# A graph-attention tower on one core: part of a histogram as signs on ScalarE, and destination scores summed in PSUM from bf16 one-hots

**Trace summary.** The page is one execution under the profiler, slowest core; times in us unless marked ns, Lnnn a source line. Parts: engine busy times, 40 slices in busy tenths (PEclk is TensorE's granted clock), DMA queues, the critical chain, the costliest instruction groups (busy, mean ns, idle before and its releaser), DMA issues. The chain is left out here.

```text
span 1153.9 us, 10813 instructions
## 1 busy us (share of the span) xinstructions
PE 474.1 (41%) x3583; PEld 376.4 (33%) x3583; DVE 680.3 (59%) x2435; ACT 131.0 (11%) x247; POOL 202.8 (18%) x213
## 2 busy tenths in 40 slices
PE   6963546337218896779863501010058300000000
PEld 6653546237215443468763301010037300000000
DVE  5999999478767865578692300000001599992087
ACT  2310000033011322300110200000013000000011
POOL 0000000000000000100000777767700000003621
PEclk9996676759656997776855655555556555555555
DMA  6000000100000000000001110001100000003001
GB/s 142 1 1 1 1 1 1 39 2 4 2 1 2 1 1 1 20 1 1 1 1 23 21 10 10 10 9 9 10 1 1 1 0 0 0 0 113 9 0 36
DMA packets 30498, 14.11 MB, mean 12 GB/s; under 512 B 25289, under 2 KB 30025, under 8 KB 30033
## 3 DMA queue, kind: packets, MB, share of 16 engines
q1 hardware_dynamic: 21376, 9.89, 3.3%
q0 software_dynamic: 6144, 2.37, 2.4%
q10 hardware_dynamic: 2904, 0.98, 0.5%
HBM read 8.51 MB, written 4.72 MB: 11 GB/s over the span
## 5 line engine op out<-in xcount | busy, mean ns | idle before, releaser
L1848 POOL DMA_INDIRECT gathered<-node_table,list_src_i x160 | 151.8, 949 | 53.7 <-issue 53.7
L1894 DVE TENSOR_TENSOR expert_out<-bank,e_b 128x512 f32<-128x512 f32 x16 | 11.1, 691 | 246.7 <-remote 149.7
L434 PE MATMUL bank<-dst_one_hot 128*128 128x128 bf16 x1024 | 73.9, 247 | 67.5 <-DVE dst_one_hot L497 67.5
L434 PEld LDWEIGHTS bank<-dst_one_hot 128*128 128x128 bf16 x1024 | 72.6, 114 | 69.2 <-DVE dst_one_hot L497 69.2
L1882 PE MATMUL bank<-e_w,segment_rows 128*128 128x64 f32 x256 | 47.4, 368 | 95.3 <-issue 52.9
L1882 PEld LDWEIGHTS bank<-e_w,segment_rows 128*128 128x128 f32 x256 | 46.1, 281 | 100.4 <-issue 56.2
L497 DVE TENSOR_SCALAR dst_one_hot<-dst_hi 128x256 bf16<-128x256 bf16 x512 | 75.1, 351 | 1.1 <-ACT edge_keys_then_tokens L379 1.0
L1869 PE MATMUL bank<-h_features,e_w 64*128 64x512 f32 x64 | 28.7, 938 | 113.3 <-ACT segment_rows L1908 92.1
L497 DVE TENSOR_SCALAR dst_one_hot<-dst_lo 128x256 bf16<-128x256 bf16 x512 | 74.2, 350 | 0.0
L1854 POOL DMA_INDIRECT node_rows<-segment_table,segment_end_i x32 | 30.2, 944 | 226.1 <-DMA segment_table<-segment_rows 216.7
L1869 PEld LDWEIGHTS bank<-h_features,e_w 64*128 64x128 f32 x64 | 13.6, 287 | 124.2 <-ACT segment_rows L1908 95.8
(11 more groups left out here) (407 smaller groups left out, 1100.1 us busy)
## 6 DMA issues: line engine op xcount, KB each, us to landing
segment_table<-segment_rows SPq DMA_DIRECT2D x1, 3072.0 KB, 8.7
gathered<-node_table,list_src_i POOLq DMA_INDIRECT x160
dst_one_hot<-in_L_ffn_edge_index SPq DMA_DIRECT2D x2, 1024.0 KB, 7.1
out_dram<-edge_keys_then_tokens SPq DMA_DIRECT2D x4, 256.0 KB, 3.6
images<-in_x SPq DMA_DIRECT2D x2, 441.0 KB
images<-in_x ACTq DMA_DIRECT2D x2, 441.0 KB
e_w<-in_L_ffn_W SPq DMA_DIRECT2D x6, 128.0 KB
node_rows<-segment_table,segment_end_i POOLq DMA_INDIRECT x32
```

The source lines that it names most:

```text
L434: ins = pe.matmul(G.bank[0][:, 0:P], hot[u][:, b, 0:64, i:i + PAIR], hot[u][:, b, 64:P, i:i + PAIR], start=False, stop=True, skip_group_ch ...
L1848: pool.indirect_dma_start(Gt[:, j, :], None, A["table"], bass.IndirectOffsetOnAxis(ap=G.src_i[:, j:j + 1], axis=0)).then_inc(gat, 16)
```

**Timings so far.**

| what | us |
|---|---|
| median of 3 runs | 1152.65 |
| lowest and highest of them | 1150.45, 1159.19 |
| the profiled execution, own time | 1155.74 |
| its span | 1153.9 |
| DVE busy in the span | 680.3 (59%) |
| PE busy | 474.1 (41%) |
| POOL busy | 202.8 (18%) |
| ACT busy | 131.0 (11%) |

**Task.**

```python
def _L1_ffn_ref(x, W_gat, att_src, att_dst, b_gat, ..., edge_index):   # x: 64 x 64 x 64, so M = 4096 nodes
    h = (x_flat @ W_gat).reshape(M, HEADS, NUM_EXPERTS)                # 4 heads x 4
    src = jnp.concatenate([edge_index[0], loops])                      # 262144 edges, and a loop for each node
    dst = jnp.concatenate([edge_index[1], loops])
    a_src = (h * att_src).sum(-1)
    a_dst = (h * att_dst).sum(-1)
    e = jax.nn.leaky_relu(a_src[src] + a_dst[dst], negative_slope=0.2)
    e_max = jax.ops.segment_max(e, dst, num_segments=M)
    ee = jnp.exp(e - e_max[dst])
    denom = jax.ops.segment_sum(ee, dst, num_segments=M)
    alpha = ee / (denom[dst] + 1e-16)
    agg = jax.ops.segment_sum(h[src] * alpha[:, :, None], dst, num_segments=M).reshape(M, 16) + b_gat
    scores = _layernorm(agg, ln_gamma, ln_beta).reshape(M, HEADS, NUM_EXPERTS).mean(1)
    ...
    for ei in range(NUM_EXPERTS):                                      # gated by the softmax of the top two scores
        hh = jax.nn.gelu(x @ W1[ei] + b1[ei], approximate=False)
        out = out + g[..., None] * (hh @ W2[ei] + b2[ei])
```

**Patch.** Three things are changed.

1. In the histogram, 24 of the 64 values of `lo` (40 to 63) are no longer one-hot rows of DVE. ACT writes in their place the sign of `lo - (v - 0.5)`, which is +1 or -1, into the same rows of the buffer (`signs_of`). The matmuls are the same; their column for v then holds (edges with lo >= v) minus (edges with lo < v). DVE undoes this once at the end: a count is half the difference of neighbouring columns, and the column past the last comes from the sum of the one-hot columns. PE now waits for both writers of a round, and round 1 has one waiting place with the later ones. The biases are made at the start from an iota of POOL.
2. In the graph stage, the node at each list place is compared with the 32 node numbers in bf16 (`at_node`, 8192 elements, laid out in pairs). The same 0/1 array gives the number of edges of each node, by seven additions of halves, and from it the ends of the runs (a scan from the last node to the first), and it serves as a factor for the destination's scores: for each node and head one multiply-add that keeps the sum in PSUM, in banks 4 and 5. Two copies bring it to `edge_dst`. The first layer of the experts gives up these two banks and is two steps deep, and the place of `layer2` in PE's order moves by one step.
3. The pass is written out once ahead of the loop (`one_pass(0, True)`), the loop runs over further passes inside a branch, and in the first pass the 16 `keep_experts` stand behind the destination's scores.

```diff
+SIGNS = 24
+HOTS = 64 - SIGNS
...
+                def signs_of(q):
+
+                    if q >= 2:
+                        act.wait_ge(used_s, q - 1)
+                    x = lo[:, q * W:(q + 1) * W].rearrange("p (b i) -> p b i", i=RUN)
+                    for k in range(SIGNS):
+                        ins = act.activation(hot[q % 2][:, :, 64 + HOTS + k, :], x, ACT.Sign, bias=edge[:, k:k + 1])
+                    ins.then_inc(signs_s, 1)
+
+                act.wait_ge(edge_s, 1)
+                act.wait_ge(float_s, 4)
                 for j in range(8):
+                    if j == 4:
+                        signs_of(0)
                     act.wait_ge(h_mm, j + 1)
                     act.activation(G.hT[:, :].rearrange("d (r j) -> d r j", j=8)[:, :, j],
                                    G.bank[1 + j % 7][:, 0:NTOK // 16], ACT.Identity, bias=bias[:, 0:1]
                                    ).then_inc(h_act, 1)
+                for q in range(1, NS):
+                    signs_of(q)
...
                 pe.wait_ge(hot_s, 1)
+                pe.wait_ge(signs_s, 1)
                 count(0)
                 for j in range(4, 8):
                     embed(j)
-                pe.wait_ge(hot_s, 2)
-                count(1)
-                for q in range(2, NS):
+                for q in range(1, NS):
                     pe.wait_ge(hot_s, q + 1)
+                    pe.wait_ge(signs_s, q + 1)
                     count(q % 2)
...
-                    for half_of, at in ((hi, 0), (lo, 64)):
+                    for half_of, at, values in ((hi, 0, 64), (lo, 64, HOTS)):
...
-                        for v in range(64):
+                        for v in range(values):
...
+                o.mark(dve.tensor_copy(by_lo[:, :, 0:HOTS], by_pair[:, :, 0:HOTS]))
+                o.mark(dve.tensor_copy(signs[:, :, 0:SIGNS], by_pair[:, :, HOTS:64]))
+                o.then(dve.tensor_reduce(by_hots[:, :], by_pair[:, :, 0:HOTS], AX_X, ALU.add))
+
+                o.then(dve.scalar_tensor_tensor(out=signs[:, :, SIGNS], in0=by_hots[:, :], scalar=-2.0,
+                                                in1=signs[:, :, 0], op0=ALU.mult, op1=ALU.subtract))
+                o.then(dve.tensor_tensor(by_lo[:, :, HOTS:64], signs[:, :, 0:SIGNS], signs[:, :, 1:SIGNS + 1],
+                                         ALU.subtract))
+                o.then(dve.tensor_scalar(by_lo[:, :, HOTS:64], by_lo[:, :, HOTS:64], 0.5, None, ALU.mult))
...
+        own_score = [G.bank[4 + i][:, :].rearrange("p (h n) -> p h n", h=2) for i in range(2)]
...
-                        if n >= 3:
-                            pe.wait_ge(gelu_s, 2 * (n - 3) + u + 1)
-                        pe.matmul(G.bank[2 * (n % 3) + u][:, :], W1[r, e, :], G.hT[r, g * TILE:(g + 1) * TILE], start=True,
+                        if n >= 2:
+                            pe.wait_ge(gelu_s, 2 * (n - 2) + u + 1)
+                        pe.matmul(G.bank[2 * (n % 2) + u][:, :], W1[r, e, :], G.hT[r, g * TILE:(g + 1) * TILE], start=True,
...
-                    if n % EXP1 == 2 and n > EXP1:
+                    if n % EXP1 == 1 and n > EXP1:
                         layer2(n // EXP1 - 1)
...
-                for n in range(2 * NT):
-                    keep_experts(dve, n)
...
-                with dve.Fori(0, n) as k:
+                def one_pass(k, first):
...
-                    f.then(dve.tensor_tensor(ge[:, :, :], G.sorted[:, :].unsqueeze(1).to_broadcast([P, NC, PART]),
-                                             thr[:, :].unsqueeze(2).to_broadcast([P, NC, PART]), ALU.is_ge))
-                    f.then(dve.tensor_reduce(endf[:, :], ge[:, :, :], AX_X, ALU.add))
...
+                    f.then(dve.tensor_copy(loc_b[:, :], loc[:, :]))
+                    f.then(dve.tensor_tensor(
+                        at_node[:, :, :].rearrange("p c (n i) -> p c n i", i=2),
+                        loc_b[:, :].rearrange("p (n i) -> p n i", i=2).unsqueeze(1).to_broadcast([P, NC, PART // 2, 2]),
+                        nodes[:, :, :].unsqueeze(2).to_broadcast([P, NC, PART // 2, 2]), ALU.is_equal))
+                    left = PART // 2
+                    f.then(dve.tensor_tensor(halves[:, :, :], at_node[:, :, 0:left], at_node[:, :, left:PART], ALU.add))
+                    while left > 2:
+                        left //= 2
+                        f.then(dve.tensor_tensor(halves[:, :, 0:left], halves[:, :, 0:left], halves[:, :, left:2 * left],
+                                                 ALU.add))
+                    f.then(dve.tensor_tensor(counted[:, :], halves[:, :, 0], halves[:, :, 1], ALU.add))
+                    f.mark(dve.tensor_scalar(have[:, :], counted[:, :], 0.0, None, ALU.is_gt))
+                    f.then(dve.tensor_tensor_scan(endf[:, ::-1], ones_c[:, :], counted[:, ::-1], 0.0, ALU.mult, ALU.add))
...
-                    f.then(dve.memset(AD[:, :, :], 0.0))
                     for c in range(NC):
-                        own_score = (Wt, MB)[c % 2]
                         for h in range(HEADS):
-                            f.mark(dve.tensor_scalar(own_score[:, h, :], loc[:, :], float(NC + c),
-                                                     G.tab[:, c, 20 + h:21 + h], ALU.is_equal, ALU.mult))
+                            to, score = own_score[h // 2][:, h % 2, :], G.tab[:, c, 20 + h:21 + h]
+                            if c == 0:
+                                f.mark(dve.tensor_scalar(to, at_node[:, c, :], score, None, ALU.mult))
+                            else:
+                                f.mark(dve.scalar_tensor_tensor(out=to, in0=at_node[:, c, :], scalar=score, in1=to,
+                                                                op0=ALU.mult, op1=ALU.add))
                         f.wait()
-                        f.mark(dve.tensor_tensor(AD[:, :, :], AD[:, :, :], own_score[:, :, :], ALU.add))
+                    for i in range(2):
+                        f.mark(dve.tensor_copy(AD[:, 2 * i:2 * i + 2, :], own_score[i]))
                     f.wait()
+                    if first:
+                        for i in range(2 * NT):
+                            keep_experts(dve, i)
...
+                one_pass(0, True)
+                with dve.If(n > 1):
+                    with dve.Fori(1, n) as k:
+                        one_pass(k, False)
```

More of the change, by code:

```diff
@@ L325, in tokens_and_counts @@
         zero = st.sb("zero_weights", [P, P], BF16)
+        edge_i = st.sb("sign_edges_i", [P, SIGNS], I32)
+        edge = st.sb("sign_edges", [P, SIGNS])
+        signs = st.sb("sign_sums", [P, PAIR, SIGNS + 1])
+        by_lo = st.sb("counts_by_lo", [P, PAIR, 64])
+        by_hots = st.sb("counts_of_one_hots", [P, PAIR])
+        edge_i_s, edge_s, signs_s = st.sem("sign_edges_int"), st.sem("sign_edges_ready"), st.sem("signs_made")
         par = st.sb("hi_parity", [P, PAIR, 2])
@@ L391, in _ @@
                                    ).then_inc(h_act, 1)
+                for q in range(1, NS):
+                    signs_of(q)
             @block.gpsimd
             def _(pool):
+                pool.iota(edge_i[:, :], [[1, SIGNS]], base=HOTS, channel_multiplier=0).then_inc(edge_i_s, 1)
                 pool.wait_ge(near_s, 1)
@@ L462, in _ @@
                 dve.memset(zero[:, :], 0.0).then_inc(zero_s, 1)
+                dve.wait_ge(edge_i_s, 1)
+                o.then(dve.tensor_copy(edge[:, :], edge_i[:, :]))
+                dve.tensor_scalar(edge[:, :], edge[:, :], -1.0, 0.5, ALU.mult, ALU.add).then_inc(edge_s, 1)
                 dve.wait_ge(e_in, 32)
@@ L1775, in graph_and_experts @@
         MSG = sb("edge_msg", [P, 16, PART])
-        ge = MSG[:, :, :].rearrange("p f n -> p (f n)").bitcast(BF16).rearrange("p (c n) -> p c n", c=NC)
+        at_node = MSG[:, :, :].rearrange("p f n -> p (f n)").bitcast(BF16).rearrange("p (c n) -> p c n", c=NC)
+        halves = sb("node_edges_by_place", [P, NC, PART // 2], BF16)
+        loc_b = sb("list_node_bf16", [P, PART], BF16)
+        nodes = sb("nodes_twice", [P, NC, 2], BF16)
+        counted = sb("node_edges", [P, NC])
+        ones_c = sb("ones_by_node", [P, NC])
+        own_score = [G.bank[4 + i][:, :].rearrange("p (h n) -> p h n", h=2) for i in range(2)]
         R = sb("segment_rows", [P, PART, ROW])
@@ L1835, in _ @@
             def _(pool):
-                pool.iota(thr_i[:, :], [[NTOK, NC]], base=KEY_SET, channel_multiplier=0).then_inc(iota_s, 1)
+                pool.iota(nodes_i[:, :], [[1, NC]], base=NC, channel_multiplier=0).then_inc(iota_s, 1)
                 pool.iota(row_i[:, :], [[0, NC]], base=0, channel_multiplier=PART).then_inc(iota_s, 1)
@@ L1907, in _ @@
                             act.wait_ge(l2_mm, CPT * g)
-                        act.activation(HH[:, u, e, :], G.bank[2 * (n % 3) + u][:, :], ACT.Gelu, bias=b1[:, e:e + 1]
+                        act.activation(HH[:, u, e, :], G.bank[2 * (n % 2) + u][:, :], ACT.Gelu, bias=b1[:, e:e + 1]
                                        ).then_inc(gelu_s, 1)
```

(9 more changed lines are left out.)

7 lines of the change are left out of this document (2 added, 5 removed).

**Effect.** Change in run time: -8.9%.

The changed kernel takes 1049.61 us (median of 10 runs, 1043.95 to 1056.13) where the one before takes 1152.95 (1149.69 to 1159.19). The ratio is 0.911, with a 95% interval of 0.908 to 0.914, so about 103 us less. The prediction was 1043, with a range of 1027 to 1090. The profiled execution took 1050.78, with a span of 1049.0.

A forecast was written before the change was run, and what follows sets the result against it. DVE was taken to bound stage 1, and its 99.0 us behind the last expert part, after PE's crawl under the gather, the graph stage. 1155.74 - 18.5 - 91 = 1046, less 3.1: 1043; range 1027 to 1090, own range 1027 to 1059.

The forecast's parts named there:

- Part 1: Stage 1, histogram: ACT's signs replace 24 one-hot rows of DVE per round; 18.5 us gained, 26.5 with fast Signs.
- Part 2, what leaves the path: Graph stage: 99.0 us of DVE work between last expert part and first scan move under the gather; net gain 91.
- Part 2, the length of the moved work: Graph stage, under the gather: DVE starts at 647.8 and gives out the first expert part at 712 (699 to 762).
- rival 2: Graph stage: DVE crawls under the gather too, 1.4 us for each of some 165 steps; 1084 us in all; chance 0.08.
- the slack up to 755 us: Graph stage: PE's second part came at 754.7 whatever DVE did, so DVE's moved steps cost nothing until then.
- The term of 4 us for the two-deep first layer: Experts: with banks for two steps, PE waits for two more Gelus and parts come later; 4 us, bounds 0 and 15.
- The gather: Graph stage: DVE's work beside it lengthens POOL's gather by 1 us, at most 4.
- PE crawls: Graph stage, under the gather: PE runs at about a twelfth of its pace, expert parts 44.5 us apart.
- slow pairs: Graph stage, comparison and additions: if bf16 pairs miss their pace, 1.06 ns an element adds 9 us.
- 99 - 15 - 4 - 3: Lower bound of part 2's gain: 99 us less the upper bounds for first layer and gather, and the branch; given as 76.

The follow-up runs named there:

- early_keeps: The whole change, but DVE takes the first expert part out behind node 18 and the second behind node 26 of the destination's scores: 1040.22 us, ratio 0.902.
- sums_sbuf: The whole change, but the multiply-adds keep their sums in `edge_dst` in SBUF, without the two copies, and `layer1` is three deep again: 1040.07 us, ratio 0.903.
- gather64: The whole change, but only the first 64 of the list's 160 gathers are issued, the other rows staying zero: 933.74 us.
- paced: The whole change, with four memsets of one element on GpSimd behind each gather: 1006.91 us.
- before_paced: The kernel before, with nothing of the change, and with four memsets of one element behind each gather: 1051.24 us, ratio 0.913.
- one_report: The whole change, but only the last of a node's four multiply-adds raises DVE's semaphore: 1049.69 us.
- half_part: The whole change, but `layer2` leaves out the matmuls of the second 64 input features, so 8 loads and 8 matmuls for a part: 1031.23 us.

**Why the prediction was right, and where it was not.**

- *Part 1* was right in its mechanism and nearly in size. A Sign of 0.41 us (I took 0.40), a wait of 8.31 (8.0), undoing 1.2 (1.5), rounds of 14.9 (14.7). 17.6 us at the gather's start and 0.982 by the run alone, about 20 us, stand beside 18.5.
- *Part 2, what leaves the path*, was right: all 99.0 us. The comparison took 4.43 (4.6), the additions 5.6 (4.6), a multiply-add at full pace 0.42 (0.38), the branch 2.7 (3).
- *Part 2, the length of the moved work*, failed. The step "DVE starts at 647.8 ... and gives out the first expert part at 712" came to 770.26, past even its upper bound of 762: 68 of the 128 steps and the copies ran in the crawl. I had argued against rival 2 (DVE crawls too) with DVE's rows of 0.69 us "inside the crawl as outside it". A row's length doesn't tell when its end is reported; the idle time behind it does. Rival 2 was right in kind, with its 1.4 us for a step, and wrong in price: the first 60 multiply-adds and all that lay ahead of them were through before the queue bound. That 58 us of delay left the time only 7 us above the forecast comes from the slack up to 755 us, and from a crawl that let four parts out by its end in this kernel, in the one before and in `early_keeps` alike. The forecast had counted on the slack, but not on using it up; to that extent the near hit was luck.
- *The term of 4 us for the two-deep first layer* was put on the wrong cause. The last part came 8.2 us late in place of 5, and `early_keeps` shows that DVE's late taking did it. I had said that past 755 each us would cost one; 15 us past it cost some 8.
- *The gather* was slowed by some 5 us (4.5 of them in two rows, 3.42 beside the comparison and 1.08 beside the first addition), past the bound of 4, and none of it counted, as it ended long before the experts. The trace shows a gather row of 4.36 us beside the 4.43 of the comparison, and 0.94 beside the multiply-adds. This agrees with the Trainium skill, "SBUF — State Buffer", section "Who interferes with whom", in the clause that a VectorE step with two operands in SBUF shuts out a GpSimd step that reads SBUF. The multiply-adds of `sums_sbuf`, also with two tensors in SBUF, lengthened only half of the rows, mostly to 1.01.
- *"PE crawls"*, on which the bound was read, was the wrong name: what is late are the reports, of PE and DVE alike, 1.40 us each. That it depends on the gather is shown (`gather64`), and so is that four memsets behind each gather take most of it away (`paced`, `before_paced`); that it goes by instructions is shown (`one_report`, `half_part`). That the surplus of the gather's pace over its reports makes the queue is argued: it gives the right end for 64 and for 160 gathers, but not why parts stay 9.5 us apart beside the memsets. What carries the reports is open. The Trainium skill, "NOTIFIC — the notification-queue block", section "7.1 Overflow: three behaviours, one of which stalls the engine", says that this block's inner pipeline holds its producers back rather than lose a record; the 1.40 us for each instruction would fit that, but no run here tells it from another shared path. Nor does any tell whether an execution that leaves no trace crawls; all times here are of traced executions.

Two slips in the bounds move nothing: slow pairs would have added 8 us, not 9, and 99 - 15 - 4 - 3 is 77, not 76. In the sum 17.6 + 90.8 - 3.4 came to 105.0 where I had 18.5 + 91 = 109.5, with the branch in the 91. The time lies 7 us above the forecast, inside its own range.

**What to carry to other kernels.**

When an engine waits beside a long run of small gathers though the rows of its partner are short, divide the idle time by the partner's instructions: a fixed time for each points to reports that queue, and then fewer instructions, or small steps of the issuing engine between the gathers (here 0.2 us for each in the mean), can do as much as moving work about. Before work is moved under such a gather, its price there is its count of instructions times that time, not its busy time. And try the small remedy at the cause alone: here four memsets did as much as the whole change, and both together still gained.

**What had not been expected.**

- Beside gathers issued every 1.25 us each instruction of another engine is reported 1.40 us behind the one before, and some 16 pass at once first. It lasts until about 1.40 us times the number of gathers behind the first one, though the last packets have moved some 15 us earlier.
- Four memsets of one element behind each gather, with gathers 1.45 us apart in the mean in place of 1.25, bring the parts from 43 to 9.5 us apart, and the whole kernel from 1050 to 1007 us.
- Sums in SBUF, which lengthen half of the gathers beside them from 0.95 to 1.01 us, make the kernel, with its first layer three deep again, 10 us faster than sums in PSUM.
